# Audio tower: numerators of two examples in one group of matmuls, their context placed by DMAs

## Chip, core and metric

The kernel runs on one core of one Trainium2 chip. The metric is device time in microseconds (us). The kernel before takes 631.93 us (median of 3 runs, 631.76 to 632.52).

## What is computed

For 64 examples of audio: frames, spectrum, mel energies, 13 cepstral values and a projection to 192 numbers per frame (125 frames, called S), then one layer of linear attention with random features, and one layer of a mixing block. The change lies in the attention:

```python
def softmax_kernel(data, proj, is_query):              # 12 heads of 16, 64 features (M)
    data_dash = einsum('bhsd,md->bhsm', data_normalizer * data, proj)
    diag = 0.5 * data_normalizer**2 * sum(data * data, -1, keepdims=True)
    stab = max(data_dash, -1) if is_query else max(data_dash, (-2, -1))
    return ratio * (exp(data_dash - diag - stab) + 1e-4)
qp, kp = softmax_kernel(q, proj, True), softmax_kernel(k, proj, False)
d_inv = 1 / einsum('bhsm,bhm->bhs', qp, sum(kp, axis=2))     # denominators
ctx   = einsum('bhsm,bhsd->bhmd', kp, v)                     # context
out   = einsum('bhsm,bhmd,bhs->bhsd', qp, ctx, d_inv) @ Wo   # numerators, over denominators
```

## The kernel before

It has three stages: tokens (to some 70 us), attention (to about 370 us) and mixing (to the end), the last two overlapping over 16 joint steps. Within attention one step works on one example, as a software pipeline: in step t, PE (the matmul engine) computes the raw products and maxima of example t, expands keys and queries of example t-7 (`KQ`), the context of example t-9 (`CT`), the numerators of example t-10 (`NU`), the transposes back of example t-11 (`BK`) and the projection of example t-12 (`PJ`, `ATT_SKEW`). The order on each engine is written out by hand in `step` and `step1` of `tensor`, `scalar`, `vector` and `gpsimd` in `attention`; between engines there are only semaphores. Sixteen steps are written out, then a hardware loop of 4 steps runs to t = 63, and `both` in the kernel's body interleaves attention steps 64 to 79 with the first 16 steps of mixing.

The names of one step, in the order of PE: `expand_k` (L855), `dash` 0 (L847), the transposes of z (L876), `expand_k`, back (L885: nT to B_R), `dash` 1, context (L906: 12 matmuls into B_C), `expand_q` (L862), raw (L917), transposes of rn (L925), `dash` 2, `expand_q`, numerators (L946: 6 matmuls of 32 columns of the array each, into B_R), `dash` 3, projection (L959). A matmul of `dash` may start when the maxima two before it are taken, since two banks alternate.

ACT (ScalarE) makes exponentials kf and qf from the expansions, copies the numerators from B_R (csum, L993, the sums over the constant 1e-4; nT, L999), and copies zT, sq and rnT. DVE (VectorE) takes four maxima of `dash` (mx, L1033), the diagonal dg (L1085), the reciprocals of the denominators (rden, L1045), their product with the numerators (rn, L1060), the context (cbd, L1070) and the residual (h, L1091). The context comes out of PE as two heads for each of six pairs, in three parts to be summed; the lower 64 rows belong to one head, the upper 64 to the other, and DVE writes each half into its own columns of cbd with a reduction of 64 rows each, so that one matmul of 32 rows of output serves both heads. The rest of cbd stays zero. POOL (GpSimd) splits kf into kh and kl. SP (SyncE) has no work in attention.

The first steps of each fourth step also carry a transpose of the key maxima, a reduction (stab) and an addition (off) on DVE.

Of the kernel before, what the change touches and what calls it, by code (L numbers as in the profile page):

```python
# [27 lines left out]
ATT_SKEW, FFN_SKEW = 12, 16  # L28
# [15 lines left out]
def audio_tower(nc, ins, out):  # L44
# [10 lines left out]
    with ctx:  # L55
# [140 lines left out]
        with nc.Block() as block:  # L196
            @block.sync
            def _(sp):
                att["sync"](sp)
                pipeline(sp, mix["sync"](sp), BATCH, 16, FFN_SKEW)  # L200
                sp.wait_ge(mix["stored"], 16 * BATCH)

            @block.tensor
            def _(pe):
# [12 lines left out]
                def both(b, t):  # L217
                    att0(b, b % 4, b // 4)
                    mix0(t, t % 16, t // 16)
                    att1(b, b % 4, b // 4)  # L220
                    mix1(t, t % 16, t // 16)
                    mix2(t, t % 16, t // 16)
# [4 lines left out]
            def _(act):  # L227
# [10 lines left out]
                def opening_piece(b):  # L238
                    att0(b, b % 4, b // 4)

                def both(b, t):
                    att1(b, b % 4, b // 4)
                    att0(b + 1, (b + 1) % 4, (b + 1) // 4)
                    mix0(t, t % 16, t // 16)
# [4 lines left out]
            def _(dve):  # L249
# [11 lines left out]
                def both(b, t):  # L261
                    att0(b, b % 4, b // 4)
                    mix0(t, t % 16, t // 16)
                    att1(b, b % 4, b // 4)
# [5 lines left out]
            def _(pool):  # L270
# [3 lines left out]
                def att_step(t, j, i):  # L274
# [3 lines left out]
                    if isinstance(t, int) and 12 <= t < 16:  # L278
                        clear(t % 2, t // 2 - 5)
# [4 lines left out]
                def both(b, t):  # L284
                    att0(b, b % 4, b // 4)
# [28 lines left out]
def joined(eng, att, mix, both, before=None):  # L314

    head, start = -(-(ATT_SKEW + 1) // 4), BATCH - EARLY
    for t in range(4 * head):
        att(t, t % 4, t // 4)
    with eng.Fori(head, start // 4) as i:
        for j in range(4):  # L320
            att(i * 4 + j, j, i)
    for t in range(start // 4 * 4, start):
        att(t, t % 4, t // 4)
# [448 lines left out]
def attention(nc, sb, sem, bank, v):  # L772
# [12 lines left out]

    mx_all = sb("mx_all", [S, BATCH, HEADS])
# [9 lines left out]
    kf = [sb(f"kf{i}", [S, HEADS * M]) for i in range(2)]  # L796
    kh = [sb(f"kh{i}", [SP, HEADS * M], f16) for i in range(2)]
    kl = [sb(f"kl{i}", [SP, HEADS * M], f16) for i in range(2)]
    qf = [sb(f"qf{i}", [128, HH, SP]) for i in range(4)]
    cbd = [sb(f"cbd{i}", [128, HH, RP]) for i in range(2)]  # L800
    nT = [sb(f"nT{i}", [128, 2, S]) for i in range(2)]
    csum = [sb(f"csum{i}", [128, 2]) for i in range(2)]
    rden = [sb(f"rden{i}", [S, HEADS]) for i in range(2)]
    rn = [sb(f"rn{i}", [S, HEADS * NY]) for i in range(2)]
# [10 lines left out]
    ysum_in = sem("ysum_in")  # L815

    Z, KQ, CT, NU, BK, PJ = 6, 7, 9, 10, 11, ATT_SKEW

    def dash_bank(t, c):
        wide = isinstance(t, int) and t < WIDE  # L820
        return (B_M[0], B_M[1], B_C, B_T)[c] if wide else B_M[c % 2]

# [12 lines left out]
    def sync(sp):  # L835
        sp.wait_ge(g["sum"], 8)
        sp.dma_start(yk_all[S:SP, :, :, :].rearrange("p b r n -> p b (r n)"), zt_all[0:1, :, YS:YS + 3 * R1]).then_inc(ysum_in, 16)
        sp.wait_ge(ysum_in, 16)

    def tensor(pe):  # L840
# [25 lines left out]
        def step(t, j, i):  # L866
# [29 lines left out]
            if there(b, BATCH):  # L896
                pe.wait_ge(g["kl"], b + 1)
                if due(b) and (isinstance(b, int) or (j - CT) % 4 in (1, 2)):
                    pe.wait_ge(d["cbd"], b)
                y = yk_all[:, bass.ds(b, 1), :, :].rearrange("p b r n -> p b (r n)")  # L900
                if opening(b):
                    pe.wait_ge(ysum_in, 16)
                    pe.wait_ge(g["zero"], 11)
# [16 lines left out]
            if there(b, BATCH):  # L920
                if isinstance(b, int):
                    pe.wait_ge(d["rn"], b + 1)
                pe.wait_ge(a["z"], t - Z + 1 if there(t - Z, BATCH) else BATCH)
                for n in range(2):
                    last = nc.tensor.transpose(B_T[0:HH * NY, (2 + n) * S:(3 + n) * S],  # L925
                                               rn[(j - PJ) % 2][:, n * HH * NY:(n + 1) * HH * NY], ident[0:S, 0:S])
# [12 lines left out]
            if there(b, BATCH):  # L939
                if isinstance(b, int):  # L940
# [10 lines left out]
        def step1(t, j, i):  # L951
# [12 lines left out]
    def scalar(act):  # L964
        act.wait_ge(d["clear"], 1)

        def keys(b, u, half):
# [3 lines left out]
            if opening(b) and half == 0:  # L971
                act.wait_ge(g["zero"], 11)
# [5 lines left out]
        def queries(b, u, half):  # L978
            act.wait_ge(p["eq"], 2 * b + 1 + half)
            nc.scalar.activation(qf[u % 4][:, 3 * half:3 * half + 3, 0:S],  # L980
# [3 lines left out]
        def step(t, j, i):  # L984
# [6 lines left out]
            if there(b, BATCH):  # L991
                act.wait_ge(p["num"], b + 1)
                nc.scalar.activation(csum[(j - BK) % 2][:, :],  # L993
                                     B_R[:, 0:2 * SP].rearrange("p (n s) -> p n s", n=2)[:, :, S], ACT.Copy).then_inc(a["csum"], 1)
            b = t - BK
            if there(b, BATCH):
                act.wait_ge(a["csum"], b + 1)
                for n in range(2):
                    last = nc.scalar.activation(nT[(j - BK) % 2][:, n, :], B_R[:, n * SP:n * SP + S], ACT.Identity,  # L999
                                                bias=csum[(j - BK) % 2][:, n:n + 1])  # L1000
                last.then_inc(a["nT"], 1)
        def step1(t, j, i):
# [7 lines left out]
            if there(t - KQ, BATCH):  # L1010
                keys(t - KQ, j - KQ, 1)
                queries(t - KQ, j - KQ, 0)
# [693 lines left out]
```

## Time and profile before

| | us |
|---|---|
| median of 3 runs | 631.93 |
| the profiled execution's own time | 631.95 |
| its span, first to last instruction | 630.0 |
| busy share of PE, DVE, ACT, POOL (page) | 94%, 85%, 80%, 51% |
| mean granted TensorE clock (share of full) | 0.973 |

Outside its span the execution has 1.95 us. In a timeline a row is the start in us from the span's start, the time that it took, engine, line, operation, output and inputs, and how many instructions were merged. Matmuls are pipelined: their starts, not their lengths, show what they cost PE. PEld is the weight load of PE. SPq is SP's queue, where DMAs are issued.

### The profile page before, as it was taken

The page shows a single profiled execution, that of the slowest core. Times are in us where ns is not written, and L with a number is a line of the kernel's source. Part 1 is how long each engine was busy: PE and PEld are TensorE (multiplying, and loading weights), DVE is VectorE, ACT ScalarE, POOL GpSimd, SP SyncE. Part 2 cuts the span into 40 slices and gives each one's busy share as a digit, 9 for nine tenths or more (in the row PEclk, how much of TensorE's full clock was granted, in tenths as well). Part 3 has the DMA queues.
Part 4 walks back from the last instruction along what each step waited for, and adds up shares of the span by engine and source line. Part 5 has one row for each costly group of instructions (what it writes and reads, how often), then busy time and mean ns, then how long its engine had stood idle before and what let it go on. Part 6 is the DMA issues. An engine that isn't in the chain of part 4 may idle for free.

```text
span 630.0 us, 18690 instructions
## 1 busy us (share of the span) xinstructions
PE 592.2 (94%) x5453; PEld 480.0 (76%) x5453; DVE 536.7 (85%) x1746; ACT 503.8 (80%) x1549; POOL 323.5 (51%) x553
## 2 busy tenths in 40 slices
PE   5898688999999999999999889999999999999986
PEld 2554335788888888888877768999999999999874
DVE  1689878999999999999988788888888888888663
ACT  3899736999999999999998568777777777787763
POOL 2336765987777777777778143333333333333220
PEclk9999756999999999999999999999999999999999
DMA  4530000000000000000000000000000000000011
GB/s 121 121 81 14 5 2 1 3 3 0 0 0 0 0 0 0 0 0 0 0 2 3 1 2 19 24 23 26 24 24 24 24 24 23 21 23 26 26 32 37
DMA packets 20015, 11.95 MB, mean 19 GB/s; under 512 B 10335, under 2 KB 19684, under 8 KB 19976
## 3 DMA queue, kind: packets, MB, share of 16 engines
q1 hardware_dynamic: 19418, 11.33, 6.6%
q8 instruction: 19, 0.31, 0.2%
q10 hardware_dynamic: 558, 0.14, 0.1%
q14 instruction: 20, 0.16, 0.1%
HBM read 5.21 MB, written 6.14 MB: 18 GB/s over the span
## 4 chain that ended last, share of the span: by engine, by line
PE 72%; DVE 10%; issue 2%; ACT 2%; DVEq 0%
PE bank L1358 8%; PE bank L847 7%; PE bank L959 7%; PE bank L1303 6%; PE bank L946 6%; PE bank L1331 6%; PE bank L1344 3%; PE bank L1374 3%; PE bank L855 3%; PE bank L1375 3%; PE bank L1318 3%; PE bank L862 2%; PE bank L1286 2%; PE bank L885 2%; PE bank L906 2%
## 5 line engine op out<-in xcount | busy, mean ns | idle before, releaser
L1163 POOL TENSOR_TENSOR kl<-kf,kh 125x768 f16<-125x768 f32 x64 | 105.1, 1642 | 9.4 <-POOL kh L1157 1.1
L975 ACT ACTIVATE kf<-bank,ln 125x384 f32<-125x384 f32 x128 | 74.4, 582 | 10.5 <-PE bank L855 5.5
L980 ACT ACTIVATE qf<-bank,ln 128x375 f32<-128x375 f32 x128 | 73.5, 574 | 1.8 <-PE bank L862 0.5
L1157 POOL CAST kh<-kf 125x768 f16<-125x768 f32 x64 | 52.6, 822 | 39.7 <-ACT kf L975 39.6
L1421 ACT ACTIVATE f_prob<-bank,f_nmax 125x125 f32<-125x125 f32 x192 | 67.3, 362 | 6.6 <-DVE f_nmax L1499 6.2
L1627 POOL TENSOR_TENSOR f_rstd<-f_vare,neg_half 125x1 f32<-125x1 f32 x64 | 36.7, 574 | 66.8 <-DVE f_vare L1503 66.6
L1033 DVE TENSOR_REDUCE mx_all<-bank 125x384 f32 (+1 forms) x128 | 67.3, 531 | 0.1
L1033 DVE TENSOR_REDUCE mxk<-bank 125x6 f32<-125x384 f32 x128 | 65.4, 552 | 2.2 <-PE bank L847 0.8
L1070 DVE TENSOR_REDUCE cbd<-bank 64x90 f32<-64x270 f32 x128 | 55.3, 432 | 0.9
L959 PE MATMUL bank<-w_vo,rnT 84*125 84x192 f32 x256 | 52.6, 328 | 1.2 <-ACT rnT L1021 1.2
L1467 DVE TENSOR_TENSOR h_all<-bank,h_all 125x192 f32 (+1 forms) x64 | 22.7, 355 | 32.3 <-PE bank L1375 31.4
L847 PE MATMUL bank<-w_q,ysT_all 84*125 84x384 bf16 x128 | 45.3, 360 | 3.1 <-DVE mxk L1033 2.2
L847 PE MATMUL bank<-w_ke,ysT_all 84*125 84x384 bf16 x128 | 47.5, 381 | 0.0
L946 PE MATMUL bank<-qf,cbd 128*32 128x126 f32 x768 | 40.0, 279 | 4.3 <-DVE rn L1060 2.5
L959 PEld LDWEIGHTS bank<-w_vo,rnT 84*125 84x125 f32 x256 | 42.0, 187 | 2.1 <-ACT rnT L1021 1.9
L862 PE MATMUL bank<-zT,w_qe 120*128 120x125 bf16 x384 | 42.6, 219 | 0.1
L855 PE MATMUL bank<-w_ke,zT 120*125 120x384 bf16 x128 | 42.3, 334 | 0.0
L1410 ACT ACTIVATE f_mixT<-bank 128x375 f32<-128x375 f32 x32 | 15.5, 484 | 32.6 <-PE bank L1321 32.6
L999 ACT ACTIVATE nT<-bank,csum 128x125 f32<-128x125 f32 x128 | 39.7, 362 | 2.1
L1358 PE MATMUL bank<-f_zTh,f_wh 128*128 128x504 f32 x96 | 40.3, 420 | 0.4 <-ACT f_q L1399 0.4
L1331 PE MATMUL bank<-f_wh,f_zTh 128*125 128x224 f32 x128 | 40.6, 317 | 0.0
L1389 ACT ACTIVATE f_zTh<-bank 128x250 fp32r<-128x250 f32 x64 | 24.3, 380 | 19.8 <-PE bank L1286 18.7
(238 smaller groups left out, 2127.9 us busy)
## 6 DMA issues: line engine op xcount, KB each, us to landing
out<-h_all SPq DMA_DIRECT2D x64, 93.8 KB
xg<-in_x SPq DMA_DIRECT2D x16, 195.3 KB
f_w<-in_f_w SPq DMA_DIRECT2D x1, 304.0 KB
f_w<-in_f_w SPq DMA_DIRECT2D x2, 152.0 KB
wqk_a<-in_wq SPq DMA_DIRECT2D x1, 144.0 KB
wqk_a<-in_wk SPq DMA_DIRECT2D x1, 144.0 KB
wv_a<-in_wv SPq DMA_DIRECT2D x1, 144.0 KB
projb<-in_projb SPq DMA_DIRECT2D x1, 144.0 KB
```

The source lines that it names most:

```text
L847: nc.tensor.matmul(dash_bank(t, c)[0:S, 0:HALF], ysT_all[:, t, :], w[0:KY, (c % 2) * HALF:(c % 2 + 1) * HALF], start=True, stop=True).then ...
L855: nc.tensor.matmul(B_X[half][0:S, 0:HALF], zT[u % 2][:, 1, :], w_ke[:, half * HALF:(half + 1) * HALF], start=True, stop=True).then_inc(p[" ...
L946: last = nc.tensor.matmul(B_R[c:c + RP, q * SP:(q + 1) * SP], cbd[(j - NU) % 2][:, n, :], qf[(j - NU) % 4][:, n, :], start=True, stop=True)
L959: last = nc.tensor.matmul(B_RAW[0:S, 0:DIM], rnT[(j - PJ) % 2][:, n, :], w_vo[:, n, :], start=(n == 0), stop=(n == 1))
L975: nc.scalar.activation(kf[u % 2][:, half * HALF:(half + 1) * HALF], B_X[half][0:S, 0:HALF], ACT.Exp, bias=ln4[0:S, :]).then_inc(a["ek"], 1)
L980: nc.scalar.activation(qf[u % 4][:, 3 * half:3 * half + 3, 0:S], B_X[half][:, 0:3 * S].rearrange("p (n s) -> p n s", n=3), ACT.Exp, bias=l ...
L1033: nc.vector.reduce_max(mx_all[:, t, c * HH:(c + 1) * HH] if c < 2 else mxk[:, j, (c - 2) * HH:(c - 1) * HH], dash_bank(t, c)[0:S, 0:HALF]. ...
L1070: last = nc.vector.reduce_sum(cbd[(j - CT) % 2][rows, :, w * R1:(w + 1) * R1], B_C[rows, 0:HH * 3 * R1].rearrange("p (n w r) -> p n r w", ...
L1163: nc.gpsimd.tensor_tensor(kl[(j - KQ) % 2][0:S, :], kf[(j - KQ) % 2][:, :], kh[(j - KQ) % 2][0:S, :], ALU.subtract).then_inc(g["kl"], 1)
L1331: nc.tensor.matmul(B_V[0:S, 0:DIM + NH], zpart(x, u, s)[:, 0:S], w[:, r, 2 * DIM:FW], start=(k == 0), stop=(k == len(PASSES) - 1), skip_gr ...
L1358: last = nc.tensor.matmul(B_TILE[(n + u) % 2][:, 0:G * SP], w[:, r, n * 128:(n + 1) * 128], zpart(x, u).rearrange("p b s -> p (b s)"), sta ...
L1421: last = nc.scalar.activation(prob[u][:, e, 0:S], B_S[0:S, e * S:(e + 1) * S], ACT.Exp, bias=nmax[u][:, e:e + 1], accum_out=prob[u][:, e, ...
```

## The change

Numerators are now computed for two examples together in every second step (odd t): 24 short matmuls (12 matmuls of two records each) that are three groups of four tiles, where two steps had two groups each, the second half full. B_R holds three blocks of 126 columns. In the next, even step ACT makes one csum of three columns and three nT, PE transposes three, DVE takes one reciprocal (24 columns) and one product (336 columns), and the projection takes examples one by one, one step later (`ATT_SKEW` 13). DVE reduces the context in one instruction over all 128 rows into a new buffer csqz, and SP issues two DMAs per example that place the two halves of rows into their columns of cbd: 64 rows of 6 pieces of 16 values (64 bytes). PE's numerators wait for these DMAs. SP therefore has steps, in a loop as the others. cbd has 4 buffers (2 before), qf 6 (4 before), nT, csum and rden one (2 before). All attention loops unroll 8 steps. To make room, some tiles of mixing (q0, k2) move to memory that attention uses, and their clearing moves from attention to mixing's steps 6 to 11 on POOL.

```diff
-ATT_SKEW, FFN_SKEW = 12, 16
+ATT_SKEW, FFN_SKEW = 13, 16
 ...
             def _(sp):
-                att["sync"](sp)
-                pipeline(sp, mix["sync"](sp), BATCH, 16, FFN_SKEW)
+                att0, mix0 = att["sync"](sp), mix["sync"](sp)
+                def both(b, t):
+                    att0(b, b % 8, b // 8)
+                    mix0(t, t % 16, t // 16)
+                joined(sp, att0, mix0, both)
 ...
-    head, start = -(-(ATT_SKEW + 1) // 4), BATCH - EARLY
-    for t in range(4 * head):
-        att(t, t % 4, t // 4)
-    with eng.Fori(head, start // 4) as i:
-        for j in range(4):
-            att(i * 4 + j, j, i)
+    head, start = -(-(ATT_SKEW + 1) // 8), BATCH - EARLY
+    for t in range(8 * head):
+        att(t, t % 8, t // 8)
+    with eng.Fori(head, start // 8) as i:
+        for j in range(8):
+            att(i * 8 + j, j, i)
 ...
+    qf_even = [sb(f"qf_even{i}", [128, HH, SP]) for i in range(4)]
+    qf_odd = [sb(f"qf_odd{i}", [128, HH, SP]) for i in range(2)]
+    cbd = [sb(f"cbd{i}", [128, HH, RP]) for i in range(4)]
+    csqz = [sb(f"csqz{i}", [128, HH, RP // 2]) for i in range(4)]
 ...
+        def step(t, k, i):                                   # SP
+            b, u = t - CT, (k - CT) % 4
+            if there(b, BATCH):
+                sp.wait_ge(d["cbd"], b + 1)
+                for w in range(2):
+                    rows = slice(64 * w, 64 * w + 64)
+                    sp.dma_start(cbd[u][rows, :, w * RP // 2:(w + 1) * RP // 2], csqz[u][rows, :, :]).then_inc(cbd_in[u % 2], 16)
 ...
-            if there(b, BATCH):
-                pe.wait_ge(a["nT"], b + 1)
-                for n in range(2):
-                    last = nc.tensor.transpose(B_R[0:S, NB + n * 128:NB + (n + 1) * 128], nT[(j - BK) % 2][:, n, :], ident[:, :])
+            if (j - BK) % 2 and there(b, BATCH):
+                pe.wait_ge(a["nT"], pairs(i, j, BK) + 1)
+                for n in range(3):
+                    last = nc.tensor.transpose(B_R[0:S, n * 128:(n + 1) * 128], nT[:, n, :], ident[:, :])
 ...
             b = t - NU
-            if there(b, BATCH):
-                if isinstance(b, int):
-                    pe.wait_ge(d["cbd"], b + 1)
-                if due(b):
-                    pe.wait_ge(d["rn"], b)
-                for n in range(HH):
-                    c, q = RP * (n % 4), n // 4
-                    last = nc.tensor.matmul(B_R[c:c + RP, q * SP:(q + 1) * SP], cbd[(j - NU) % 2][:, n, :],
-                                            qf[(j - NU) % 4][:, n, :], start=True, stop=True)
+            if (j - NU) % 2 and there(b, BATCH):
+                c = pairs(i, j, NU)
+                for x in cbd_in:
+                    pe.wait_ge(x, 32 * (c + 1))
+                if due(b - 1):
+                    pe.wait_ge(d["rn"], c)
+                for n in range(PAIR):
+                    u, q, c = k - NU - 1 + n // HH, n // 4, RP * (n % 4)
+                    last = nc.tensor.matmul(B_R[c:c + RP, q * SP:(q + 1) * SP], cbd[u % 4][:, n % HH, :],
+                                            qf(u)[:, n % HH, :], start=True, stop=True)
 ...
                 dve.wait_ge(p["ctx"], b + 1)
-                for w in range(2):
-                    rows = slice(64 * w, 64 * w + 64)
-                    last = nc.vector.reduce_sum(cbd[(j - CT) % 2][rows, :, w * R1:(w + 1) * R1],
-                                                B_C[rows, 0:HH * 3 * R1].rearrange("p (n w r) -> p n r w", n=HH, w=3), AX)
-                last.then_inc(d["cbd"], 1)
+                nc.vector.reduce_sum(csqz[(j - CT) % 4][:, :, 0:R1],
+                                     B_C[:, 0:HH * 3 * R1].rearrange("p (n w r) -> p n r w", n=HH, w=3), AX).then_inc(d["cbd"], 1)
```

## Rows read from the trace of the kernel before

**Rows 1.** Windows: stretch, length, busy us of each engine, clock, DMA share, GB/s.
```profile
140.00:319.00 179.00, 177.43 (x2186) 146.07 (x2185) 176.97 (x483) 169.10 (x463) 130.80 (x149) 1.00 0.00 0
...
203.41:207.23 3.82, 3.75 (x50) 3.11 (x49) 3.78 (x11) 3.65 (x11) 3.44 (x3) 1.00 0.00 0
```

**Rows 2.** The chain that ended last: two projections four steps apart.
```profile
143.68 0.68 PE bank L959 x4
...
159.26 0.65 PE bank L959 x4
```

**Rows 3.** Timeline of DVE, from one residual to the next.
```profile
203.41 0.35 DVE L1091 TENSOR_TENSOR h_all<-bank,h_all 125x192 f32 x1
203.68 0.55 DVE L1033 TENSOR_REDUCE mx_all<-bank 125x384 f32 x1
204.14 0.22 DVE L1045 RECIPROCAL rden<-bank 125x12 f32<-125x12 f32 x1
204.28 0.50 DVE L1033 TENSOR_REDUCE mx_all<-bank 125x384 f32 x1
204.69 0.32 DVE L1060 TENSOR_TENSOR rn<-bank,rden 125x168 f32<-125x168 f32 x1
204.92 0.88 DVE L1070 TENSOR_REDUCE cbd<-bank 64x90 f32<-64x270 f32 x2
205.83 1.02 DVE L1033 TENSOR_REDUCE mxk<-bank 125x6 f32<-125x384 f32 x2
206.77 0.54 DVE L1085 TENSOR_REDUCE dg_all<-sq 125x384 f32 x1
```

**Rows 4.** Timeline of PE, from one last `dash` to the next.
```profile
205.62 0.38 PE L847 MATMUL bank<-w_ke,ysT_all 84*125 84x384 bf16 x1
...
207.09 0.38 PE L885 MATMUL bank<-ident,nT 128*125 128x128 f32 x2
207.31 0.33 PE L847 MATMUL bank<-w_q,ysT_all 84*125 84x384 bf16 x1
...
208.88 0.63 PE L946 MATMUL bank<-qf,cbd 128*32 128x126 f32 x12
209.44 0.38 PE L847 MATMUL bank<-w_ke,ysT_all 84*125 84x384 bf16 x1
```

**Rows 5.** Waits of PE's weight loads, 140 to 319 us: total, times, longest.
```profile
PEld bank L847 <- issue: 9.0, 46, 0.2
PEld bank L946 <- DVE rn L1060: 7.4, 34, 0.2
```

**Rows 6.** Timeline of ACT, the two copies nT out of B_R.
```profile
206.09 0.62 ACT L999 ACTIVATE nT<-bank,csum 128x125 f32<-128x125 f32 x2
```

**Rows 7.** A DMA within the core's memory: size, us to landing; its packets; its windows.
```profile
yk_all<-zt_all SPq DMA_DIRECT2D x1, 5.6 KB, 2.4
...
DMA packets 80, 0.01 MB, mean 1 GB/s; under 512 B 80, under 2 KB 80, under 8 KB 80
...
93.00:93.10 0.10, 0.10 (x1) 0.00 (x0) 0.10 (x2) 0.00 (x0) 0.00 (x0) 0.50 0.08 10
...
93.40:93.50 0.10, 0.06 (x1) 0.09 (x1) 0.10 (x1) 0.10 (x1) 0.00 (x0) 0.50 0.10 10
```

**Rows 8.** Packets in 2.9 to 3.3 us, then in 15.7 to 16.0 us.
```profile
DMA packets 146, 0.06 MB, mean 144 GB/s; under 512 B 130, under 2 KB 146, under 8 KB 146
...
DMA packets 146, 0.03 MB, mean 89 GB/s; under 512 B 146, under 2 KB 146, under 8 KB 146
```

**Rows 9.** An output's DMA in a loop: what it waits for, its issue, its packets' window; last landing.
```profile
423.79 0.36 DVE L1467 TENSOR_TENSOR h_all<-bank,h_all 125x192 f32 x1 [0.89 <-PE bank L1375]
...
424.33 0.27 SPq L1272 DMA_DIRECT2D out<-h_all  x1
...
425.10:425.20 0.10, 0.10 (x4) 0.10 (x2) 0.10 (x1) 0.10 (x1) 0.00 (x0) 1.00 0.27 69
...
SPq L196 <- DMA out<-h_all: 2.0, 1, 2.0
```

More of the change, by code:

```diff
@@ L784, in attention @@
     WIDE = 5
+    kf = [sb(f"kf{i}", [S, HEADS * M]) for i in range(2)]
+    kh = [sb(f"kh{i}", [SP, HEADS * M], f16) for i in range(2)]
+    kl = [sb(f"kl{i}", [SP, HEADS * M], f16) for i in range(2)]
     mx_all = sb("mx_all", [S, BATCH, HEADS])
@@ L795, in attention @@
     zT = [sb(f"zT{i}", [KZ, 2, S], bf16) for i in range(2)]
[L796 to L804, printed above, removed]
+    qf_even = [sb(f"qf_even{i}", [128, HH, SP]) for i in range(4)]
+    qf_odd = [sb(f"qf_odd{i}", [128, HH, SP]) for i in range(2)]
+    cbd = [sb(f"cbd{i}", [128, HH, RP]) for i in range(4)]
+    csqz = [sb(f"csqz{i}", [128, HH, RP // 2]) for i in range(4)]
+    nT = sb("nT", [128, 3, S])
+    csum = sb("csum", [128, 3])
+    rden = sb("rden", [S, 2 * HEADS])
+    rn = [sb(f"rn{i}", [S, 2 * HEADS * NY]) for i in range(2)]
     rnT = [sb(f"rnT{i}", [HH * NY, 2, S]) for i in range(2)]
@@ L814, in attention @@
     YS = 2 * KB + KY
-    ysum_in = sem("ysum_in")
+    ysum_in, cbd_in = sem("ysum_in"), [sem(f"cbd_in{i}") for i in range(2)]
     Z, KQ, CT, NU, BK, PJ = 6, 7, 9, 10, 11, ATT_SKEW
+    PAIR = 2 * HH
     def dash_bank(t, c):
@@ L821, in dash_bank, with qf, pairs, numerators @@
         return (B_M[0], B_M[1], B_C, B_T)[c] if wide else B_M[c % 2]
+    def qf(k):
+        return qf_odd[k % 4 // 2] if k % 2 else qf_even[k % 8 // 2]
+    def pairs(i, j, skew):
+        return 2 * i + (j - skew) // 2
+    def numerators():
+        return B_R[0:S, 0:PAIR * RP].rearrange("p (n w r) -> p n w r", n=PAIR, w=2)[:, :, :, 0:R1]
     def ysum(piece):
@@ L864, in expand_q, with step @@
             last.then_inc(p["eq"], 1)
-        def step(t, j, i):
+        def step(t, k, i):
+            j, i = k % 4, 2 * i + k // 4
             if there(t - KQ, BATCH):
@@ L990, in step, with step1 @@
             b = t - BK
[L991 to L1000, printed above, removed]
+            if (j - BK) % 2 and there(b, BATCH):
+                act.wait_ge(p["num"], pairs(i, j, BK) + 1)
+                nc.scalar.activation(csum[:, :], B_R[:, 0:3 * SP].rearrange("p (n s) -> p n s", n=3)[:, :, S], ACT.Copy)\
+                    .then_inc(a["csum"], 1)
+                act.wait_ge(a["csum"], pairs(i, j, BK) + 1)
+                for n in range(3):
+                    last = nc.scalar.activation(nT[:, n, :], B_R[:, n * SP:n * SP + S], ACT.Identity, bias=csum[:, n:n + 1])
                 last.then_inc(a["nT"], 1)
-        def step1(t, j, i):
+        def step1(t, k, i):
+            j, i = k % 4, 2 * i + k // 4
             if there(t - KQ, BATCH):
@@ L1039, in step @@
             b = t - BK
-            if there(b, BATCH):
-                u = (j - BK) % 2
-                num = B_R[0:S, NB:NB + HH * RP].rearrange("p (n x) -> p n x", x=RP)[:, :, 0:2 * R1]\
-                    .rearrange("p n (w r) -> p n w r", w=2)
-                dve.wait_ge(p["back"], b + 1)
-                nc.vector.reciprocal(rden[u][:, :].rearrange("p (n w) -> p n w", w=2), num[:, :, :, NY]).then_inc(d["rden"], 1)
+            if (j - BK) % 2 and there(b, BATCH):
+                dve.wait_ge(p["back"], pairs(i, j, BK) + 1)
+                nc.vector.reciprocal(rden[:, :].rearrange("p (n w) -> p n w", w=2), numerators()[:, :, :, NY]).then_inc(d["rden"], 1)
             if j == 0 and there(t - 4, BATCH):
@@ L1100, in gpsimd @@
             nc.gpsimd.memset(kl[i][:, :], 0.0).then_inc(g["zero"], 1)
-        for i in range(2):
-            nc.gpsimd.memset(cbd[i][:, :, :], 0.0).then_inc(g["zero"], 1)
-        for i in range(4):
-            nc.gpsimd.memset(qf[i][:, :, S:SP], 1.0).then_inc(g["zero"], 1)
+        for x in cbd + csqz:
+            nc.gpsimd.memset(x[:, :, :], 0.0).then_inc(g["zero"], 1)
+        for x in qf_even + qf_odd:
+            nc.gpsimd.memset(x[:, :, S:SP], 1.0).then_inc(g["zero"], 1)
         def value_sums(half):
@@ L1205, in ffn_late_tiles @@
     gprod = sb("f_gprod", [S, G, NE, NH + 1])
+    q0 = [sb(f"f_q0{i}", [HD, G, S + 2]) for i in range(2)]
+    k2 = [sb(f"f_k2{i}", [128, G, S]) for i in range(2)]
     veven, vodd = sb("f_veven", [SP, 8, DIM]), sb("f_vodd", [SP, 4, DIM])
@@ L1208, in ffn_late_tiles @@
     qk2 = [sb(f"f_qk2{i}", [128, G, S]) for i in range(2)]
+    top = [sb(f"f_top{i}", [S, G, NE]) for i in range(2)]
     prob = [sb(f"f_prob{i}", [S, NE, SP]) for i in range(2)]
@@ L1241, in ffn @@
                                      "gsum", "grec", "top", "rden", "mixw", "prob", "out")}
[L1242 removed]
+    g = {n: sem(f"fg_{n}") for n in ("set", "edge", "low", "rstd", "prod", "gate", "shift", "less", "keep", "kept")}
     stored, bv_in = sem("stored"), sem("bv_in")
```

107 lines of the change are left out of this document (60 added, 47 removed).

## Prediction

> **What bounds the kernel now.** I read the page first: PE is busiest over the whole, but a share over three stages says little about one of them. So I cut the span into windows. From 140 to 319 us, the loop of attention, DVE is busy 176.97 of 179.00 us, PE 177.43 (with lengths that overlap) and ACT 169.10 [rows 1]. A single step of 3.82 us has 3.78 us of DVE in it and 3.65 of ACT. Two projections four steps apart in the chain of waits give 159.26 - 143.68 = 15.58 us [rows 2], that is 7.79 us per pair of steps. Four plain steps are 4 x 3.82 = 15.28, so the extras of every fourth step cost 0.30, or 0.15 per pair.
>
> The timelines then show who waits. DVE's instructions follow each other without a gap [rows 3]. PE waits for DVE's product rn before its numerators, 7.4 us over 34 times, 0.22 each, and loses 0.2 us ahead of the `dash` behind them, 46 times [rows 5]. So DVE is the bound, PE is right behind it: 3.82 - 0.22 = 3.60 us per step without that wait.
>
> **The change part by part**, per pair of steps.
>
> DVE. The starts give what each instruction costs in the queue [rows 3]: cbd 0.91 for two (204.92 to 205.83), rden 0.14 (204.14 to 204.28), rn 0.23 (204.69 to 204.92). The context now takes one reduction instead of two, 0.45 less per step, 0.91 per pair. It is over 128 rows instead of 64; the reduction over 125 rows of 384 elements at 0.50 to 0.55 us against 0.44 over 64 rows of 270 says that rows cost nothing. One rden goes, 0.14. One rn goes, and the other has 336 elements for 168: its length of 0.32 grows by at most 0.18, so 0.05 less. DVE: 7.64 - 1.10 = 6.54, with extras 6.69.
>
> PE. Three transposes back instead of four: 207.09 to 207.31 is two, so 0.11 less [rows 4]. The numerators: from their start to the next `dash` is 209.44 - 208.88 = 0.56, of which 0.20 is the loss behind the group [rows 4, 5], so 12 records issue in 0.36. 24 records in one group cost between 3/4 of 0.72 (if what counts is full rounds, three instead of four) and 0.72; I take 0.63, and 0.20 once: 0.83 for 1.12 before, 0.29 less. PE: 7.20 - 0.11 - 0.29 + 0.15 = 6.95. If rounds bring nothing it is 7.04. ACT loses one csum and one nT (0.62 for two [rows 6]) and had 2 x 3.65 [rows 1], so about 6.9. PE would be the next bound, at 6.95 for 7.79.
>
> The new wait. The numerators of the odd step need the context of an example whose context matmuls run one step earlier, and now two DMAs lie between. Behind that wait PE has everything: `dash` 3, the projection, the next step's expansions and context. So one pair is a circle: numerators at N, then `dash` 3 at N + 0.83, its maximum on DVE at N + 1.26 (0.38 for the matmul [rows 4] and 0.05 for the signal, an estimate), then by DVE's starts [rows 3] dg after 0.47, h after 0.46, maximum 0.27, rden 0.46, maximum 0.14, rn 0.41, and cbd 0.23 + 0.18 for the longer product: it starts at N + 3.88 and ends at N + 4.32. With the 0.15 of extras, N + 4.47. (The transposes back end at N + 0.83 + 1.47 + 0.49 = 2.79, ahead of rden at 2.92; csum and three nT fit before them.) Then comes L, from cbd's end to the landing of its second DMA, and the next numerators. The period is the larger of 6.95 and 4.47 + L. L is covered up to 2.48 us, and the change breaks even at L = 3.32.
>
> L has three parts. From DVE's end to SP's issue in a loop: 424.15 to 424.33, 0.18 [rows 9]. The fixed part of a DMA: the one transfer within the core's memory lands 2.4 us after its issue, of which its 80 packets fill 0.5 us (93.0 to 93.5) [rows 7], so 1.9; the output's DMA, with an issue of only 0.27, has its first packets 0.8 after the issue, and the last one is waited for 2.0 us, packets included [rows 9]. Bounds 0.8 and 1.9; I take 1.5, as these too are issued in a loop. Third, the packets: 64 rows of 6 pieces are 384, and 16 for the semaphore (5.6 KB in pieces of 90 bytes are 64 of the 80 above), so 800 for the two DMAs. Their pace is the unknown. The 80 packets came at 6.2 ns each [rows 7]; the densest windows give 146 in 0.4 us, 2.74 ns, and 146 in 0.3 us, 2.05 ns [rows 8]; if only the 16 engines counted, 0.09 mean share x 16 x 500 ns / 80 = 9 ns in an engine, 0.6 ns each. So between 0.5 us and 5.0 us for 800. I take 2.74, between the DMA that is like these and the densest row of small packets: 2.2 us.
>
> L = 0.18 + 1.5 + 2.2 = 3.9, the period 8.35, and 0.56 more than before. From step 12 to 63 there are 26 pairs: +14.6. The 5 pairs in the joint steps have no `dash` and fewer maxima ahead of the context, and a longer wait for as much; I take 0. The pipeline's one more step puts one projection behind the rest, +0.5 at most 1. The start: POOL clears 10 more small buffers before the value sums, about 1 us, where the first context is many steps later: 0. Moved clearings of mixing fall on POOL where it is busy a third: 0, and if they delayed a step, under 1. Loop of 8: 0; a body that had to be fetched again each time would show up as DMA, and the present loops have a DMA share of 0.00 [rows 1]. Sum: 631.95 (this execution's own time, 0.02 above the median) + 15.1 = 647.
>
> A rule weighs here. In the trace no two DMAs to halves of the rows run side by side. Were they independent, 400 packets and 0.3 for the second issue would count, L = 3.1, the period 7.55 and the sum 626. The Trainium skill, DMA: Bandwidth & Descriptors, section Rules for kernel authors, says of two transfers to disjoint partition halves not to bother, as they share the same engines and serialize; by it both DMAs' packets count, as I have them.
>
> **Rivals.**
>
> Landing inside the cover (faster). If the packets' pace is near that of the engines (0.5 us for all) L is 0.18 + 1.5 + 0.3 + 0.5 = 2.5, and the wait disappears; up to L = 3.32, a pace of about 2 ns, it still pays. Then PE sets the end at 6.95 to 7.1 (three engines above 93% disturb each other): 26 x 0.69 to 0.84 is 18 to 22 less, and 612 to 630 over the case. For it: the row at 2.05 ns is of small packets. Against it: the only row of a like DMA. The same page, section Anatomy of one DMA, gives a fixed cost of about 2.0 us and bytes/436e3 more, which for 24 KB is 2.06 us and would be this case.
>
> The queue becomes the bound (much slower). A pair issues 1600 packets; above 5 ns each that is 8 us or more, and at 6.2 ns 9.9 us, more than the circle leaves between. L = 0.18 + 1.5 + 5.0 = 6.7 and a period of 11.2: up to +3.4 x 31, 735; from a pace of 4.5 on (680).
>
> The change doesn't do what it says: rounds of four tiles are no cheaper, and PE stays at 7.04. That moves only the faster case, by 2 us, to 615 or more, and counts within it.
>
> Break-even: L within 0.05 of 3.32, no change.
>
> **How the numbers follow.** Chances: late landing as forecast (632 to 680) 0.47; inside the cover or less than break-even, faster, 0.37; queue as the bound 0.12; no change 0.04. The forecast is 647. Its own range is 635 to 672. For 8 in 10 the range takes in most of the faster case: 614 to 677. A measurement here tells 0.2%, 1.3 us. Faster 0.37, within 0.2% 0.04, slower 0.59.
>
> **What would show it.** In the changed trace, PE's numerators wait for a DMA, about 1.4 us (8.35 - 6.95) in every second step, and that wait tops PE's list; projections four steps apart are 16.7 us. DVE's busy time in the loop falls to about 80%, with one reduction of 128x90 per step at 0.43 to 0.45 and rn of 336 elements at 0.50. cbd's DMAs land 3.4 us after the first issue. The forecast is wrong if numerators don't wait for a DMA, if the landing comes under 3.1 us after cbd's end, or if the maxima, not cbd, lead to the DMA's issue.

## The result and the profile after

The changed kernel takes 627.44 us, the median of five runs (627.26 to 629.0), beside 632.52 for the kernel before on the same chip. The ratio is 0.992, with a 95% interval from 0.9902 to 0.9938: 0.8% faster. The forecast was 647.

First the loop. The windows of the changed kernel give length, busy us of PE, PEld, DVE, ACT and POOL, granted clock, DMA share and GB/s:

```profile
140.00:319.00 179.00, 171.41 (x2191) 142.00 (x2190) 161.42 (x402) 156.63 (x421) 132.34 (x150) 1.00 0.12 13
```

Before, DVE was busy 176.97 of the same 179 us [rows 1]. It now has 17.6 us of idle time, ACT has 22 and PE has 8. So none of the three is full: something holds them all. The waits of the changed kernel, 140 to 300 us (total, times, longest), say what:

```profile
ACT kf L1005 <- PE bank L881: 16.4, 21, 0.8
...
DVE mxk L1062 <- PE bank L873: 13.8, 20, 0.8
PEld bank L989 <- ACT sq L1046: 11.8, 21, 0.7
...
PE bank L989 <- ACT rnT L1050: 5.5, 11, 0.5
```

PE's projection (L989) waits for ACT, and ACT and DVE wait for PE in turn. In the kernel before the numerators waited for rn [rows 5]; that wait is gone, and none for a DMA has come. The timeline shows one such place. All rows are from the changed kernel, an even step, which has no numerators:

```profile
202.58 0.33 PE L944 MATMUL bank<-w_raw,ysT_all 84*125 84x384 bf16 x1
202.75 0.38 PE L952 MATMUL bank<-ident,rn 125*84 125x125 f32 x2
202.78 0.58 ACT L1010 ACTIVATE qf_odd<-bank,ln 128x375 f32<-128x375 f32 x1
...
203.25 0.48 ACT L1046 ACTIVATE sq<-bank 125x384 f32<-125x384 f32 x1
203.30 0.33 PE L873 MATMUL bank<-w_ke,ysT_all 84*125 84x384 bf16 x1
203.31 0.43 DVE L1093 TENSOR_REDUCE csqz<-bank 128x90 f32<-128x270 f32 x1
203.62 0.37 ACT L1050 ACTIVATE rnT<-bank 84x250 f32<-84x250 f32 x1
...
203.77 1.26 SPq L863 DMA_DIRECT2D cbd<-csqz  x2
...
204.12 0.91 PE L989 MATMUL bank<-w_vo,rnT 84*125 84x192 f32 x4 [0.50 <-ACT rnT L1050]
```

PE has done its last `dash` of the step and stands at the projection, which needs rnT; ACT ends rnT at 203.99, because it did half of the queries first. This stop of 0.5 us stands in every other even step, 11 times in 21 pairs. In the even steps between, PE's matmuls show no stop, but the weight load (PEld) still waits 0.36 us for ACT. In the kernel before, the same stretch had twelve numerators in it:

```profile
204.12 0.33 PE L917 MATMUL bank<-w_raw,ysT_all 84*125 84x384 bf16 x1
...
204.79 0.48 ACT L1017 ACTIVATE sq<-bank 125x384 f32<-125x384 f32 x1
...
205.06 0.62 PE L946 MATMUL bank<-qf,cbd 128*32 128x126 f32 x12
205.16 0.37 ACT L1021 ACTIVATE rnT<-bank 84x250 f32<-84x250 f32 x1
...
205.83 0.33 PE L959 MATMUL bank<-w_vo,rnT 84*125 84x192 f32 x1
```

rnT ended at 205.53 and PE came to the projection at 205.83. ACT was no earlier; the numerators had filled PE's time.

The odd step's timeline, with the numerators:

```profile
206.45 0.43 DVE L1093 TENSOR_REDUCE csqz<-bank 128x90 f32<-128x270 f32 x1
...
206.66 0.33 PE L888 MATMUL bank<-zT,w_qe 120*128 120x125 bf16 x3
...
206.92 0.52 PE L975 MATMUL bank<-qf_even,cbd 128*32 128x126 f32 x10
...
207.70 0.38 PE L873 MATMUL bank<-w_ke,ysT_all 84*125 84x384 bf16 x1
```

Then cbd's DMAs from 140 to 300 us (length of the issue in ns, min/median/max; landing in us):

```profile
L863 SPq DMA_DIRECT2D cbd<-csqz x84: 590/594/1586, 142.4 to 299.7; - x84
...
DMA to landing us min/median/max: 1.9/1.9/3.0
```

And the packets from 205.00 to 205.36 us, which are the first DMA's of this example:

```profile
DMA packets 400, 0.02 MB, mean 68 GB/s; under 512 B 400, under 2 KB 400, under 8 KB 400
```

Between them and the second DMA's packets, which move from 205.67 to 206.03 us, the DMA engines stand still (a window; the last two numbers are DMA share and GB/s):

```profile
205.36:205.66 0.30, 0.30 (x6) 0.20 (x4) 0.30 (x2) 0.30 (x1) 0.21 (x1) 1.00 0.00 0
```

The numerators follow the queries' matmuls without a stop, 3.18 us after the end of the last reduction that they need (203.74, in the even step above). The first DMA's issue starts 0.03 us behind the reduction, the second's some 0.6 later, each lands 1.9 after its issue, so the context is there 2.61 us after the reduction's end, about 0.56 before these numerators start.

Two marks cut every run into three stages: the squares' sum dg of the first and the last example (one per step, L1107 here and L1085 before), and the first and the last store. Rows of before and then of after:

```profile
L1085 DVE TENSOR_REDUCE dg_all<-sq x64: 542/543/553, 85.1 to 319.6; 125x384 f32 x48, 125x24 f32<-125x384 f32 x16
...
L1272 SPq DMA_DIRECT2D out<-h_all x64: 268/269/324, 383.8 to 627.3; - x64
```
```profile
L1107 DVE TENSOR_REDUCE dg_all<-sq x64: 533/541/553, 85.0 to 316.0; 125x384 f32 x48, 125x24 f32<-125x384 f32 x16
...
L1296 SPq DMA_DIRECT2D out<-h_all x64: 268/269/320, 378.3 to 622.9; - x64
```

Steps 0 to 63 took 234.5 us and take 231.0 (-3.5); from there to the first store 64.2 and 62.3 (-1.9); from the first store to the last 243.5 and 244.6 (+1.1). With -0.1 at the start that is the span's 630.0 - 625.6 = 4.4. "Pair" below is the time of two steps, from the starts of dg in steps 32 and 62, thirty steps apart: before 199.1 to 315.8, 7.78 us; after 197.3 to 312.0, 7.65.

### The profile page after: what moved, and what is told of

The parts are those of the page before. It is cut to its first block, busy times and chain, and to the rows that moved or that the text cites. A ratio compares the mean times of both kernels' runs of the same rounds, so it can differ in the third digit from the quotient of the medians.

```text
span 625.6 us, 18614 instructions
## 1 busy us (share of the span) xinstructions
PE 582.9 (93%) x5421; PEld 472.9 (76%) x5421; DVE 509.8 (81%) x1618; ACT 485.5 (78%) x1485; POOL 325.6 (52%) x561
## 4 chain that ended last, share of the span: by engine, by line
PE 69%; DVE 7%; ACT 7%; issue 4%; DMA 0%; ACTq 0%; SPq 0%; DVEq 0%
PE bank L1382 8%; PE bank L989 8%; PE bank L873 6%; PE bank L1327 6%; PE bank L1355 6%; PE bank L975 4%; PE bank L1368 3%; PE bank L881 3%; PE bank L1398 3%; PE bank L1399 3%; PE bank L1342 3%; PE bank L888 3%; PE bank L933 3%; PE bank L1310 2%; PE bank L912 2%
## 5 line engine op out<-in xcount | busy, mean ns | idle before, releaser
L1062 DVE TENSOR_REDUCE mxk<-bank 125x6 f32<-125x384 f32 x128 | 67.5, 550 | 20.0 <-PE bank L873 19.8
L989 PE MATMUL bank<-w_vo,rnT 84*125 84x192 f32 x256 | 55.3, 339 | 10.0 <-ACT rnT L1050 8.5
L989 PEld LDWEIGHTS bank<-w_vo,rnT 84*125 84x125 f32 x256 | 40.5, 187 | 17.8 <-ACT sq L1046 13.2
L1010 ACT ACTIVATE qf_odd<-bank,ln 128x375 f32<-128x375 f32 x64 | 36.8, 574 | 5.0 <-PE bank L888 3.7
L1046 ACT ACTIVATE sq<-bank 125x384 f32<-125x384 f32 x64 | 31.6, 494 | 9.8 <-PE bank L944 9.8
L1447 ACT ACTIVATION_READ_ACCUMULATOR f_prob<-bank,f_nmax 125x1 f32 x192 | 39.1, 203 | 0.0
L1382 PE MATMUL bank<-f_zTh,f_wl 128*128 128x504 f32 x96 | 38.8, 405 | 0.0
## 6 DMA issues: line engine op xcount, KB each, us to landing
out<-h_all SPq DMA_DIRECT2D x64, 93.8 KB
```

Source lines behind the costliest of these rows:

```text
L989: last = nc.tensor.matmul(B_RAW[0:S, 0:DIM], rnT[(j - PJ) % 2][:, n, :], w_vo[:, n, :], start=(n == 0), stop=(n == 1))
L1062: nc.vector.reduce_max(mx_all[:, t, c * HH:(c + 1) * HH] if c < 2 else mxk[:, j, (c - 2) * HH:(c - 1) * HH], dash_bank(t, c)[0:S, 0:HALF]. ...
L1382: last = nc.tensor.matmul(B_TILE[(n + u) % 2][:, 0:G * SP], w[:, r, n * 128:(n + 1) * 128], zpart(x, u).rearrange("p b s -> p (b s)"), sta ...
L1447: last = nc.scalar.activation(prob[u][:, e, 0:S], B_S[0:S, e * S:(e + 1) * S], ACT.Exp, bias=nmax[u][:, e:e + 1], accum_out=prob[u][:, e, ...
```

## The experiments

The stages and the pair are from each kernel's one profiled execution. The last two columns are from all its runs, and a ratio is to runs of the kernel before on the same chip beside it (631.3 to 635.6 us in all); "steps" is first dg to last dg, "joined" from there to the first store, "mixing" from first to last store.

| kernel | steps | joined | mixing | pair | median us | ratio to before, 95% |
|---|---|---|---|---|---|---|
| before | 234.5 | 64.2 | 243.5 | 7.78 | 632.52 | |
| changed | 231.0 | 62.3 | 244.6 | 7.65 | 627.44 | 0.990 to 0.994 |
| without the DMAs | 234.7 | 62.6 | 250.2 | 7.77 | 637.25 | 1.004 to 1.008 |
| three DMAs | 236.0 | 65.9 | 244.4 | 7.74 | 635.73 | 1.002 to 1.006 |
| four DMAs | 254.6 | 70.0 | 244.7 | 8.39 | 659.63 | 1.038 to 1.044 |
| ACT order | 224.9 | 62.4 | 244.5 | 7.37 | 622.54 | 0.981 to 0.986 |
| ACT order, three DMAs | 237.7 | 66.0 | 244.8 | 7.74 | 636.72 | 1.003 to 1.008 |
| projection later | 234.3 | 62.5 | 244.6 | 7.81 | 631.89 | 0.998 to 1.001 |
| loop of 8 only | 235.8 | 64.2 | 243.4 | 7.79 | 632.92 | 0.997 to 1.001 |
| both orders | 222.0 | 62.5 | 244.7 | 7.27 | 620.22 | 0.977 to 0.984 |
| both orders, no DMAs | 233.4 | 62.1 | 251.9 | 7.76 | 637.18 | 1.004 to 1.009 |

**Without the DMAs.** What are the DMAs worth by themselves?

```diff
-                nc.vector.reduce_sum(csqz[(j - CT) % 4][:, :, 0:R1], ...)
+                for w in range(2):
+                    rows = slice(64 * w, 64 * w + 64)
+                    last = nc.vector.reduce_sum(cbd[(j - CT) % 4][rows, :, w * RP // 2:w * RP // 2 + R1], ...)
```

> The changed kernel, but DVE writes each half of the context into cbd itself, with two reductions of 64 rows, and there are no DMAs; pairs, loop of 8 and all the rest stay. Theory A (a circle over ACT: numerators, csum, three nT, keys, queries, sq, rnT, projection, and PE waiting for rnT in every even step; the landing of the DMAs is covered): nothing is won by taking the DMAs away, and DVE gets 0.91 us per pair back, 6.69 + 0.91 = 7.6 beside a period of 7.68, so 627 to 632 us. Theory B (the landing of the DMAs sets the period, as the prediction had it, only with a smaller size): the wait goes and the period falls to DVE's 7.6 or below, 620 to 626.

The pair is 7.77 us and DVE is full again (windows, 140 to 319 us):

```profile
140.00:319.00 179.00, 171.41 (x2173) 140.03 (x2164) 176.51 (x437) 156.65 (x415) 130.79 (x149) 1.00 0.00 0
```

The pairing on its own brings nothing that shows in the loop (7.77 for 7.78). Of the two theories A fits, as nothing is won by taking the DMAs away, but the pair is 7.77 for its 7.68 and the time is above both expectations. The kernel's 637 is not a fair price of the DMAs, though: 5.6 us of the difference to the changed kernel lie in mixing, where the two kernels have the same code on PE, ACT, DVE and POOL (SP's loop over the stores is written in the earlier form). The waits on DVE from 440 to 522 us show where, of this kernel and then of the changed one:

```profile
DVE h_all L1481 <- PE bank L1387: 8.1, 8, 1.5
DVE h_all L1481 <- issue: 4.6, 2, 2.3
DVE f_rden L1478 <- issue: 2.5, 2, 1.4
```
```profile
DVE h_all L1493 <- PE bank L1399: 7.5, 8, 1.0
DVE f_rden L1490 <- issue: 2.5, 2, 1.3
```

"Issue" is a stop in which the engine waited for nothing that the profile shows. In the kernel without DMAs these stops stand at 447.4 and 449.8 and again at 516.5 and 519.0, one turn of mixing's loop of 16 apart. The changed kernel has one stop of 1.2 to 1.3 per turn, the kernel before none over 0.4. In the kernel without DMAs a stretch at a lower granted clock follows the first pair of stops:

```profile
447.00:457.00 10.00, 7.53 (x52) 6.58 (x50) 5.69 (x24) 4.81 (x16) 1.71 (x6) 0.83 0.06 18
```

The DMA queues tell the kernels apart. From 440 to 574 us, inside mixing's loop, the kernel before moves no instructions, and the changed one moves 11 packets of them, 8 KB each (queue, kind: packets, MB, share; before, then after):

```profile
q1 hardware_dynamic: 4290, 3.17, 8.1%
```
```profile
q1 hardware_dynamic: 4240, 3.13, 7.9%
q14 instruction: 11, 0.09, 0.2%
```

The loop-of-8 kernel has neither stops nor such packets, the kernel without DMAs has 11, the one with both orders 8 on this queue, and in all three kernels that stop some of the packets stand within 1 us of a stop. So the stops go with instructions fetched again at the turn. Why one program keeps them and another doesn't is not shown, nor whose instructions each packet holds. What is left for the DMAs is steps and joined: 297.3 against 293.3, 4.0 us.

**Four DMAs**, with as many packets in all: does the context's way set the pair, as the forecast's circle had it?

```diff
-                for w in range(2):
-                    sp.dma_start(cbd[u][rows, :, ...], csqz[u][rows, :, :]).then_inc(cbd_in[u % 2], 16)
+                for n in range(2):
+                    for w in range(2):
+                        sp.dma_start(cbd[u][rows, 3 * n:3 * n + 3, ...], csqz[u][rows, 3 * n:3 * n + 3, :]).then_inc(...)
```

> The changed kernel with four DMAs per example for two (each half of the rows in two parts of three pairs of heads): the same packets of 64 bytes, but two more issues of 0.6 us, so the landing comes at 2.65 + 1.25 = 3.9 us after the context's reduction, for a cover of 3.18 us (203.74 to 206.92). By the prediction's circle (4.47 + landing) the period is 8.37 for 7.68: +0.69 x 26 to 31 pairs, 645 to 649 us. Rival: numerators have more room than that circle says, because PE and ACT already wait elsewhere; then at most +3, 631.

Slower than either said. The timeline of this kernel, the reduction and the numerators that need it:

```profile
200.08 0.43 DVE L1094 TENSOR_REDUCE csqz<-bank 128x90 f32<-128x270 f32 x1
...
204.42 0.32 PE L976 MATMUL bank<-qf_even,cbd 128*32 128x126 f32 x4 [0.67 <-issue]
```

L is now 204.42 - 200.51 = 3.91 us: the first issue 0.02 behind the reduction, three further ones 0.65 apart (each 0.61 long), 1.85 from the last to its landing, and 0.09 from there to the numerators. In the changed kernel the numerators start at 199.30 and the next group's last reduction ends at 203.74, so the circle without L is 4.44 us, and 4.44 + 3.91 = 8.35 against a measured pair of 8.39. The circle holds. 0.74 more for 31 pairs are 23 us; what the expectation had left out is joined, 7.7 us longer. That stage has a granted clock of 0.98 here and 1.00 in the changed kernel, so a part of it may be the clock's and not the later context's.

**ACT order.** In even steps ACT squares and copies rnT before both halves of the queries:

```diff
                 keys(t - KQ, j - KQ, 1)
-                queries(t - KQ, k - KQ, 0)
+                if j % 2:
+                    queries(t - KQ, k - KQ, 0)
...
             if there(t - KQ, BATCH):
+                if j % 2 == 0:
+                    queries(t - KQ, k - KQ, 0)
                 queries(t - KQ, k - KQ, 1)
```

> The changed kernel, but in even steps ACT makes sq and rnT ahead of both queries instead of between them. Theory A: rnT ends when its inputs allow, about 0.3 us earlier, and the projection with it; 0.3 x 26 pairs gives 8 us, 619 to 621 us. Rival C (PE's own stream of matmuls is the bound at 7.6 us a pair, the gap before the projection is filled otherwise): 627 within 1. Rival D: the later first query holds up the next expansion of keys: slower, 629 to 635.

The pair falls from 7.65 to 7.37, the time by 4.9 us to 622.5: the kind that theory A named, with 4.9 us of its 8. The same even step in its timeline:

```profile
200.47 0.33 PE L944 MATMUL bank<-w_raw,ysT_all 84*125 84x384 bf16 x1
...
200.83 0.49 ACT L1047 ACTIVATE sq<-bank 125x384 f32<-125x384 f32 x1 [0.27 <-PE bank L944]
...
201.22 0.37 ACT L1051 ACTIVATE rnT<-bank 84x250 f32<-84x250 f32 x1
...
201.72 0.91 PE L989 MATMUL bank<-w_vo,rnT 84*125 84x192 f32 x4 [0.21 <-ACT rnT L1051]
```

From the raw matmul to the projection it is 1.25 us where it was 1.54. ACT now waits for the raw matmul.

**Projection later.** The other way to give ACT time: in even steps PE does the next step's first key expansion and `dash` 0 ahead of the projection, and DVE its residual one maximum later.

```diff
         def step1(t, k, i):
-            j, i = k % 4, 2 * i + k // 4
+            if k % 2:
+                projection(t, k, i)
...
                 dash(t, 0)
+            if k % 2:
+                projection(t - 1, k - 1, i0)
```

> The changed kernel, but the projection of an even step stands two matmul groups later on PE, behind the next step's first expansion of keys and its first dash, and DVE's residual behind the first maximum. Theory A: 0.33 of the 0.61 us wait per pair is filled with work, so 26 x 0.33 = 9 less, 618 to 620 us. Rival C: no change, 627 within 1. Rival D: the residual comes late for the next raw products and gives it back: 627 to 631.

631.9, no gain over the kernel before and slower than every expectation; rival D was nearest. The waits of 140 to 300 us: the projection now stands ahead of the z transposes, ACT waits for these, and PE's `dash` for DVE.

```profile
ACT zT L1044 <- PE bank L906: 16.1, 20, 1.1
...
PE bank L873 <- DVE mxk L1069: 10.6, 20, 0.6
```

**Three DMAs, on either kernel.** The second half's DMA in two pieces, once on the changed kernel and once on the ACT order:

```diff
-                for w in range(2):
+                for w, ns in ((0, (0, HH)), (1, (0, 3)), (1, (3, HH))):
```

> The changed kernel with three DMAs per example instead of two: the second half of the columns goes in two pieces of three tiles, so there are as many packets but one issue more. Theory (the circle): numerators to numerators is 4.44 us to the end of the context's reduction, and then L. With four DMAs the numerators started 3.92 us after that end, with issues 0.61 apart, so three give L = 3.31 and a pair of 7.75 us, where the changed kernel has 7.65 by its own ACT and PE waits. Some 25 pairs by 0.1 and about 1 us in the joint steps: 630 to 632. Rival: what made four DMAs slow was not the latency but the load on SP's queue or the DMA engines; the queue is idle in more than half of the pair with three (6 issues by 0.61 of 7.65), and the time stays at 627.

> The kernel with squares and rnT ahead of the queries in even steps, and three DMAs per example. Theory (the circle sets the end as soon as L is over about 3.0): the pair is again 4.44 + 3.31 = 7.75 us, the gain of the new order (7.43 per pair) goes, and the time is that of the other kernel with three DMAs, 630 to 632. Rival (one DMA more costs a fixed amount wherever it stands): 622.5 + 3, so 625 to 626.

Both pairs are 7.74, for 4.44 + 3.31 = 7.75 expected. The rows of the first kernel (the second has 3.27 for their 3.26):

```profile
199.92 0.42 DVE L1093 TENSOR_REDUCE csqz<-bank 128x90 f32<-128x270 f32 x1
...
203.60 0.32 PE L975 MATMUL bank<-qf_even,cbd 128*32 128x126 f32 x4 [0.26 <-issue]
```

In the kernels with three and four DMAs the numerators start 0.09 us behind the last landing in every pair from 190 to 305 us, so the landing binds all of them. The order that gained 4.9 us with two DMAs gains nothing with three. The medians are 4 us and more above the expectation. Joined is 3.6 longer, not 1, at a granted clock of 0.97 in both. And each has one long pair, from step 20 to 22 (8.9 and 10.7 us), as the kernel with four DMAs has (10.5). The timeline of the second kernel there, and its window behind the stop:

```profile
156.34 0.52 PE L975 MATMUL bank<-qf_even,cbd 128*32 128x126 f32 x10 [1.98 <-issue]
```
```profile
156.00:161.00 5.00, 4.66 (x48) 4.12 (x49) 2.18 (x5) 2.48 (x7) 1.90 (x2) 0.66 0.07 7
```

PE stood for 1.98 us, and in the 5 us behind that the granted clock was 0.66, a part of them at 1.2 GHz in place of 2.4. That pair took 2.7 us more than its neighbours. The first kernel's stop at the same place was 1.51 us, and the clock of the same window stayed at 1.00. What made the stops is open.

**Loop of 8 only**, on the kernel before:

```diff
-    with eng.Fori(head, start // 4) as i:
-        for j in range(4):
-            att(i * 4 + j, j, i)
+    with eng.Fori(head, start // 8) as i:
+        for j in range(8):
+            att(i * 8 + j, j % 4, i * 2 + j // 4)
```

> The kernel before with a loop body of eight steps of attention instead of four, nothing else. Theory: 0, within 1 us of 632. Rival (the length of the body or where the code behind it lies has a price of its own, as the mixing stage of the kernel without DMAs was 5.7 us longer than the others'): over 2 us in one direction, and then to be seen in the stage behind the first store.

No change: 0.9991, with 1 inside the interval.

**Both orders.** On top of the ACT order, PE's raw matmul of an even step goes behind `dash` 1, ahead of the context:

```diff
                 dash(t, 1)
+            if j % 2 == 0 and there(t, BATCH):
+                raw(t)
             b = t - CT
```

> The kernel with squares and rnT ahead of the queries in even steps; in even steps PE also does the raw projection ahead of the context matmuls, so that the squares can start at once behind the second kf. In its trace the squares waited 0.27 us for the raw matmul and the projection 0.21 us for rnT in each even step. Theory: the projection starts about 0.17 us earlier in each of 26 even steps, 4 us: 617 to 620. Rival (the pair is at 7.4 set by the circle through cbd's landing, with 2.65 us for L and 4.44 for the rest, or by PE's own work, and the wait turns up elsewhere): 621 to 623.

The first four runs gave 621.46 (619.16 to 622.23), with the profiled one reaching dg at 88.9 us. A second, longer measurement of the same kernel:

> The kernel with both changes of order in even steps once more, word for word, for a closer number: its four runs stood at 619.2 to 622.2, and its profiled execution reached the first step of attention 4 us later than the others did. Theory (that was this execution's own start, in the loads and the power spectrum ahead of attention, where nothing is changed): the first dg at 85 us, and a median of 617 to 620. Rival (the start is longer with this program): again 89 us and 621.

620.22 us (618.22 to 623.1), dg at 85.7: the late start was that execution's. The ratio to before is 0.9805 (0.9773 to 0.9837). Against the ACT order the stages alone are clear (steps 222.0 for 224.9, pair 7.27 for 7.37); the two medians are 2.3 us apart with ranges that overlap. PE is busy throughout:

```profile
140.00:319.00 179.00, 177.61 (x2298) 147.82 (x2297) 163.33 (x421) 165.86 (x440) 139.27 (x161) 1.00 0.12 14
```

But the landing is as near. Its rows, the reduction and the numerators that need it:

```profile
200.79 0.43 DVE L1101 TENSOR_REDUCE csqz<-bank 128x90 f32<-128x270 f32 x1
...
203.94 0.52 PE L980 MATMUL bank<-qf_even,cbd 128*32 128x126 f32 x10
```

They start 2.72 us behind the reduction's end, where the landing takes 2.61. In every second pair they start 0.10 to 0.11 behind the landing, and 0.09 is what they take when they do nothing but wait for it. In the pairs between it is 0.15 to 0.25. The rest of the circle is 4.5 on average, and 4.5 + 2.61 + 0.09 is 7.20, so the circle leaves this kernel at most some 0.07 per pair.

**Both orders, no DMAs:**

> The best kernel so far (squares and rnT ahead of the queries, raw matmul ahead of the context, both in even steps) without the two DMAs per example: DVE writes both halves of cbd itself with two reductions of 64 rows, and the numerators wait for DVE. Theory (both are needed: DVE's 0.9 us per pair is what the DMAs take away, and the order of ACT and PE only lets the relief be used): DVE is the bound again with a pair of 7.7 to 7.8 us, steps 12 to 62 take 193 to 195 us as in the kernel before, and attention gains nothing. Rival (the order alone brings it, and DVE has slack enough): a pair under 7.5.

A pair of 7.76 and a full DVE. Its windows, 140 to 319 us:

```profile
140.00:319.00 179.00, 172.06 (x2166) 139.69 (x2164) 176.51 (x438) 162.09 (x416) 130.93 (x148) 1.00 0.00 0
```

The orders bring nothing while DVE is the bound, and the DMAs bring 0.12 us per pair without the orders and 0.49 with them.

## Why the prediction was wrong

**What bounds the kernel before: right.** Taking DVE's second reduction away moves the pair, and giving it back (without the DMAs, in the old order or with both new ones) restores 7.77 with DVE full.

**DVE's new work: right in kind, small misses in size.** The reduction over 128 rows takes 0.43 us and rn of 336 elements 0.50, as forecast. rden of 24 elements takes 0.30 where I had left the old 0.22, and 0.26 from its start to the next, so one of them less does not save the 0.14 that I had.

**The circle without L: right.** 4.47 forecast, 4.44 measured from one group of numerators to the reduction's end, and 4.5 on average with three DMAs, with four and with both orders (4.37 in the pairs with the least, 4.73 in those with the most extras). Its form, 4.44 + L, gave 7.75 for three DMAs and 8.35 for four; 7.74 and 8.39 were measured.

**L: the step that failed.** Forecast 3.9 us, 2.6 measured, so the landing never became the bound and the sum's 0.56 more per pair did not come. Of its three parts the wake-up was 0.03 for 0.18, and the fixed part held: 1.9 to landing less 0.34 of packets is 1.56, for 1.5. The packets were mis-sized. I took 2.74 ns each, 2.2 us for 800. They move at 0.34 us / 400 = 0.85 ns, and the first DMA's lie inside the fixed part of the second. What separates the two DMAs is SP's issue of 0.6 us, not the packets; the forecast's sum had no term for that, and the faster rivals had 0.3. The bracket of 0.6 to 6.2 ns held the pace, and I took 2.74 from a window of the loads because it lay between 2.05, the densest window, and the 6.2 of the only DMA like these. But that one has 80 packets, and its short stretch tells more of when they begin and end than of the pace. With 0.85 ns the sum would have been the rival's, landing inside the cover. The Trainium skill, DMA: Bandwidth & Descriptors, section Why small descriptors are slow (HBM only), says that transfers within the core's memory don't pay the small descriptors' penalty. The 0.85 ns of these packets, against 2.05 and 2.74 in the rows of the loads [rows 8], points the same way, but no run here moves the same pieces on both paths. The Trainium skill's same page, section Anatomy of one DMA, gives a fit for DMAs that GpSimd issues. By it these would take 2.06 us, an estimate, and 1.9 was measured for them, issued by SP. The rule that two transfers to disjoint halves of the rows serialize, from the Trainium skill's same page, section Rules for kernel authors, I had used to add both DMAs' packets. Here the packets do run one set after the other (205.01 to 205.35 and 205.67 to 206.03 us), but with 0.3 us of nothing between: the issues keep them apart, and no run here puts both sets on the engines at once.

**PE's own work as the next bound: mis-sized, and not what set the end.** The rival "landing inside the cover" happened, and it had PE at 6.95 to 7.1 and 612 to 630 us. That 627 lies in this range is luck: its upper end was made for a landing near break-even, and the landing was nowhere near it. The measured pair is 7.65. Two things are in the 0.6 to 0.7. First a wait that stood in none of the cases: the group of numerators moved out of the even step had been the cover for ACT's squares and rnT, and without it PE stands at the projection for 0.5 us in every other even step, and its weight load 0.36 in the others. I had written down for edits which work hides what, but had looked at what covers the new DMA, not at what the removed matmuls had covered. The two orders, which only take that wait away, bring the pair to 7.27, 0.38 less, and 9.0 us over the steps. Second, the pair is still 7.27 then, and two terms were too small for that. One is the extras. I had added the 0.30 by which the fourth step's 4.12 exceeds DVE's 3.82. But PE waits for rn in only 34 of 46 steps [rows 5], three in four: in the fourth step that wait is missing, so against PE's own 3.60 it costs 0.52. In the last kernel, by the starts of dg, a pair without extras takes 7.02 and one with them 7.54 to 7.62. The other is the circle. The cover was measured against PE's 6.95, but with 4.5 for the circle, 2.61 to the landing and 0.09 behind it the pair cannot fall under 7.2. So PE busy for 177.61 of 179 us does not show that PE's work alone sets 7.27; which of the two ends the pairs without extras last no run separates. The group of 24 numerators itself was right (206.92 to the next `dash` at 207.70, 0.78 for 0.83). Less the 0.20 behind the group, 24 records take 0.58 where two groups of 12 took 0.72, so three rounds instead of four are cheaper.

**The joint steps: 0 forecast, -1.9 measured.** The kernels without DMAs have the same gain (62.6 and 62.1) and the one with only the loop of 8 has none (64.2), so it comes with the pairing or with what else these kernels share (one step more, moved clearings). With three DMAs the stage is 3.6 us longer and with four 7.7. I had taken 0 for a late context, and with two DMAs it was not late. A part of both is at the lower clock. **The loop of 8: 0, right. One step more:** +0.5 is less than these stages can tell. **The change around mixing: 0 forecast, +1.1 measured,** with one stop of DVE of 1.2 to 1.3 us per turn of the loop, beside instruction packets that the kernel before does not have there. I had named such packets as the sign of a body that is fetched again, and had looked for them in attention's loop only. What decides it is open, and was not tried.

Two of the three signs that I had named for being wrong came: no numerators wait for a DMA, and the landing is 2.6 us behind the reduction's end, under 3.1.

## What to carry to other kernels

When a change moves work off an engine that was next in line, ask what that work was covering: list, for the engine that loses it, every wait behind it and by how much the releaser was early. Here 0.3 us of slack turned into a stop of 0.5 us in every fourth step and a late weight load in another, and exchanging two operations on ACT and one on PE was worth more (7.2 us) than the change (5.1). A transfer whose pace is the unknown should be priced as issues, plus one latency, plus packets, each from its own row, and where the bounds are a factor of ten apart the forecast is not the middle but a choice between two cases. Compare variants stage by stage: whole times here carried up to 7 us from a loop whose code was the same on the four busy engines.

## What the runs showed of the hardware

- A DMA of 24 KB within the core's memory, 384 pieces of 64 bytes: 0.59 us of SP's queue to issue, 1.9 us from issue to landing, its 400 packets in 0.34 us. With half the pieces the issue is as long (0.61) and the landing 1.8: between these two sizes a further DMA in a row costs its issue, 0.65 us from one start to the next. The store of 93.8 KB issues in 0.27.
- PE's numerators started 0.09 us behind the last landing in every pair from 190 to 305 us of the kernels with three and four DMAs.
- A stop of PE of 1.98 us was followed by a granted clock of 0.66 over 5 us. One of 1.51 us at the same place of another kernel, and stops of 0.5 us in every fourth step, left it at 1.00.
- At a turn of a loop of 16 long steps DVE stood still for under 0.4 us, for 1.1 to 1.4 us, or for as much and 2.3 to 2.5 more. From 440 to 574 us the kernels that stopped moved 8 to 14 instruction packets of 8 KB on one queue, the two others none. What decides it stays open.
